# Two images prepared sooner, one class tile at the end, and the output's turns around the quads

### What does this kernel compute?

```python
# x: (8, 256, 64, 2) complex states; cls_tok: (1, 1, 256)
h = 2 * einsum(C_term, V).real                  # 8 images x 256 tokens x 256 channels
h = concat([cls_tok, h], axis=1)                # 257 tokens an image
# layer one: rotary positions, RMS norm of q and k, causal softmax, 16 heads of 16
h = h + attn(layernorm(h))
# the block behind it: n = layernorm(h)
hn = layernorm(n) * ln1_g + ln1_b               # layer two: biases, no mask
n2 = n + softmax(q @ k.T / 4) @ v @ wo + bo
hn2 = layernorm(n2) * ln2_g + ln2_b
idx = argmax(hn2 @ gate_w + gate_b)             # one of 8 experts for each token
moe = relu(hn2 @ w1[idx] + b1[idx]) @ w2[idx] + b2[idx]
out = h + (n2 + moe)
```

### Which lines change?

Five things are changed. Image two (job 1) has its sums, roots, scaling and turns three to five steps sooner, and image three (job 2) its statistics and normalisation five steps sooner. The first turn of the output (`out0`) goes ahead of the quads of its step, the second (`out1`) behind the quads of the same step. VectorE normalises behind the maxima in a step, not ahead of them. The class rows' second normalisation, residual, gate transposes and gate product take one tile where they took two. The routing's one-hots lose two casts and a product, the comparison `oh_lo` comes last, and the two products that make `oh_id` are GpSimd's.

```diff
@@ AT (both layers)
-         out0=10, out1=11, ...
+         out0=10, out1=10, ...
-MOVED = dict(stat={0: -24, 1: -22}, norm={0: -23, 1: -21}, ...
-             ... sums={0: -19}, root1={0: -18}, root2={0: -17},
-             v={0: -19, 1: -13}, scale={0: -16}, kturn={0: -15}, qturn={0: -14}, column={0: -13},
+MOVED = dict(stat={0: -24, 1: -22, 2: -15}, norm={0: -23, 1: -21, 2: -14}, ...
+             ... sums={0: -19, 1: -13}, root1={0: -18, 1: -12}, root2={0: -17, 1: -11},
+             v={0: -19, 1: -13}, scale={0: -16, 1: -9}, kturn={0: -15, 1: -8}, qturn={0: -14, 1: -7}, column={0: -13},
-EARLY = ("tokens", "k", "q", "v", "out", "kq0", "kq1", "kp", "qturn", "ec", "out1", "ck", "gateT", "gate")
-LATE = ("proj", "out0", "kturn", "qp", "on", "mx", "cq", "root1", "root2")
+EARLY = ("tokens", "k", "q", "v", "out", "kq0", "kq1", "kp", "qturn", "ec", "out0", "ck", "gateT", "gate")
+LATE = ("proj", "out1", "kturn", "qp", "on", "mx", "cq", "root1", "root2")
@@ constants
+    cols["none"] = 1 - valid
@@ new
+        def tiles_of(n):
+
+            return 1 if is_class(n) else 2
@@ pe_gate_turn, pe_gate, dve_second_out
-            for j in range(2):
+            for j in range(tiles_of(n)):
@@ act_gate
-            act.activation(gT[:, :, :].rearrange("p k q -> p (k q)"), ps[:, :], ACT.Copy)...
+            w = KC * tiles_of(n)
+            act.activation(gT[:, 0:w, :].rearrange("p k q -> p (k q)"), ps[:, 0:w * P], ACT.Copy)...
@@ pool_second (dve_second, dve_gate and the residual likewise)
-            n2 = rows[:, t:t + 2, 0:C]
+            u = tiles_of(n)
+            n2 = rows[:, t:t + u, 0:C]
...
-            pool.tensor_tensor(n2, n2, over(lnv[:, 0:C], 1, 2), ALU.mult).then_inc(r_hb, 1)
+            pool.tensor_tensor(n2, n2, over(lnv[:, 0:C], 1, u), ALU.mult).then_inc(r_hb, 1)
@@ dve_attention, order in a step
-                for n in who(s, "out1"):
-                    dve_out(dve, n, "out1")
+                for n in who(s, "out0"):
+                    dve_out(dve, n, "out0")
...
-                for n in who(s, "normx"):
-                    dve_norm_x(dve, n)
-                for n in who(s, "norm"):
-                    dve_norm(dve, n)
...
                 dve_max(dve, s)
...
-                for n in who(s, "out0"):
-                    dve_out(dve, n, "out0")
+                for n in who(s, "out1"):
+                    dve_out(dve, n, "out1")
...
                 for n in who(s, "maxima"):
                     dve_maxima(dve, n)
+                for n in who(s, "normx"):
+                    dve_norm_x(dve, n)
+                for n in who(s, "norm"):
+                    dve_norm(dve, n)
@@ dve_routing
+            dve.tensor_scalar(slot_lo[:, :], slot[:, :], P - 1, None, ALU.bitwise_and).then_inc(r_step, 1)
+            n_r[0] += 1
             step(dve.tensor_scalar(slot_hi[:, :], slot[:, :], 7, None, ALU.logical_shift_right))
-            step(dve.tensor_scalar(slot_lo[:, :], slot[:, :], P - 1, None, ALU.bitwise_and))
-            step(dve.tensor_copy(lof[:, :], slot_lo[:, :]))
-            step(dve.tensor_copy(hif[:, :], slot_hi[:, :]))
-            step(dve.tensor_tensor(oh_lo[:, :, :], over(tab("lane"), 1, TILES), over(lof[:, :], 2, P), ALU.is_equal))
-            step(dve.tensor_tensor(oh_hi[:, :, :], over(tab("slot_tile"), 1, TILES), over(hif[:, :], 2, SLOT_TILES), ALU.is_equal))
-            step(dve.tensor_tensor(oh_hi[:, :, :], oh_hi[:, :, :], over(tab("valid"), 2, SLOT_TILES), ALU.mult))
-            part = tab("part").rearrange("p (t a) -> p t a", a=2)
-            dve.tensor_tensor(oh_id[:, :, 0, :], oh_hi[:, :, :], over(part[:, :, 0], 2, SLOT_TILES), ALU.mult).then_inc(r_step, 1)
+            dve.tensor_tensor(lof[:, :], slot_lo[:, :], tab("none"), ALU.subtract).then_inc(r_step, 1)
             n_r[0] += 1
-            dve.tensor_tensor(oh_id[:, :, 1, :], oh_hi[:, :, :], over(part[:, :, 1], 2, SLOT_TILES), ALU.mult).then_inc(r_inv, 1)
-            dve.wait_ge(r_step, n_r[0])
+            step(dve.tensor_tensor(oh_hi[:, :, :], over(tab("slot_tile"), 1, TILES), over(slot_hi[:, :], 2, SLOT_TILES), ALU.is_equal))
+            dve.sem_inc(r_hi, 1)
+            dve.tensor_tensor(oh_lo[:, :, :], over(tab("lane"), 1, TILES), over(lof[:, :], 2, P), ALU.is_equal).then_inc(r_inv, 1)
+            dve.wait_ge(r_inv, 1)
@@ new, GpSimd, ahead of the gathers
+        def pool_routing(pool):
+
+            pool.wait_ge(r_hi, 1)
+            part = tab("part").rearrange("p (t a) -> p t a", a=2)
+            for a in range(2):
+                pool.tensor_tensor(oh_id[:, :, a, :], oh_hi[:, :, :], over(part[:, :, a], 2, SLOT_TILES), ALU.mult).then_inc(r_id, 1)
```

More of the change, by code:

```diff
@@ L77 @@
          scale=-13, kturn=-12, qturn=-11, column=-11, vb=-3, kcb=-2, maxima=-2, mx=-1, ec=2,
-         out0=10, out1=11, on=12, proj=16),
+         out0=10, out1=10, on=12, proj=16),
     dict(statx=-22, normx=-21, stat=-21, norm=-20, affine=-19, pre=-17, tokens=-16, kp=-15, qp=-13, v=-12, bias=-11,
          column=-11, qcb=-10, ck=-9, cq=-8, m3c=-6, vb=-3, kcb=-2, maxima=-2, mx=-1, ec=2,
-         out0=10, out1=11, otc=11, on=12, proj=13, res=14, stat3=15, norm3=16, affine3=17, gateT=21, gate=22),
+         out0=10, out1=10, otc=11, on=12, proj=13, res=14, stat3=15, norm3=16, affine3=17, gateT=21, gate=22),
 )
@@ L87 @@
 )
-MOVED = dict(stat={0: -24, 1: -22}, norm={0: -23, 1: -21}, tokens={0: -22, 1: -18}, kq0={0: -21, 1: -17},
-             kq1={0: -20, 1: -16}, cos={0: -20, 1: -13}, turn={0: -20, 1: -12}, add={0: -19, 1: -11}, sums={0: -19}, root1={0: -18}, root2={0: -17},
-             v={0: -19, 1: -13}, scale={0: -16}, kturn={0: -15}, qturn={0: -14}, column={0: -13},
+MOVED = dict(stat={0: -24, 1: -22, 2: -15}, norm={0: -23, 1: -21, 2: -14}, tokens={0: -22, 1: -18}, kq0={0: -21, 1: -17},
+             kq1={0: -20, 1: -16}, cos={0: -20, 1: -13}, turn={0: -20, 1: -12}, add={0: -19, 1: -11}, sums={0: -19, 1: -13}, root1={0: -18, 1: -12}, root2={0: -17, 1: -11},
+             v={0: -19, 1: -13}, scale={0: -16, 1: -9}, kturn={0: -15, 1: -8}, qturn={0: -14, 1: -7}, column={0: -13},
              gateT={14: 135, 15: 138}, gate={14: 136, 15: 139}, stat3={15: 134}, norm3={15: 135}, affine3={15: 136})
-EARLY = ("tokens", "k", "q", "v", "out", "kq0", "kq1", "kp", "qturn", "ec", "out1", "ck", "gateT", "gate")
-LATE = ("proj", "out0", "kturn", "qp", "on", "mx", "cq", "root1", "root2")
+EARLY = ("tokens", "k", "q", "v", "out", "kq0", "kq1", "kp", "qturn", "ec", "out0", "ck", "gateT", "gate")
+LATE = ("proj", "out1", "kturn", "qp", "on", "mx", "cq", "root1", "root2")
 def is_class(n):
@@ L162, in previous @@
     return order[at - 1] if at else None
-RZ_OF = count("out", "out1", "out0")
+RZ_OF = count("out", "out0", "out1")
 def constants():
@@ L407, in bass_vit_tower @@
         slot_lo = sb("slot_lo", [P, TILES], I32, moe)
-        hif = sb("hif", [P, TILES], F32, moe)
         lof = sb("lof", [P, TILES], F32, moe)
@@ L452, in bass_vit_tower @@
         r_step = sem("r_step"); r_cnt_ps = sem("r_cnt_ps");
-        r_ex = sem("r_ex"); r_inv = sem("r_inv");
+        r_ex = sem("r_ex"); r_hi = sem("r_hi"); r_id = sem("r_id"); r_inv = sem("r_inv");
         m_x = [sem(f"m_x{n}") for n in range(XB)]
@@ L519, in _ @@
             sp.dma_start(table[:, :], A["table"]).then_inc(in_tab, 16)
-            sp.wait_ge(filled, 1)
+            sp.wait_ge(filled, 2)
             sp.dma_start(rows_i[:, :, 2 * C:ROW], A["out_row"].unsqueeze(2), allow_slow_non_contiguous=True).then_inc(in_ln, 16)
@@ L940, in pe_attention @@
                     pe_class_keys(pe, n)
-                for n in who(s, "out1"):
-                    pe_turn_out(pe, n, 1)
+                for n in who(s, "out0"):
+                    pe_turn_out(pe, n, 0)
                 for n in who(s, "ck"):
@@ L951, in pe_attention @@
                     pe_project(pe, n)
-                for n in who(s, "out0"):
-                    pe_turn_out(pe, n, 0)
+                for n in who(s, "out1"):
+                    pe_turn_out(pe, n, 1)
                 for n in who(s, "kturn"):
@@ L973, in pe_routing @@
             pe.wait_ge(r_inv, 1)
+            pe.wait_ge(r_id, 2)
             for t in range(TILES):
@@ L1182, in act_gate @@
             ps = spot("gateT", n)
-            act.activation(gT[:, :, :].rearrange("p k q -> p (k q)"), ps[:, :], ACT.Copy).then_inc(b_done[USE["gateT", n][0]], 1)
+            w = KC * tiles_of(n)
+            act.activation(gT[:, 0:w, :].rearrange("p k q -> p (k q)"), ps[:, 0:w * P], ACT.Copy).then_inc(b_done[USE["gateT", n][0]], 1)
         def act_store(act, n):
@@ L1292, in tok_operands, with dve_norm_stats @@
             return x, lambda y: power(y, w), o, lambda t: t[:, 0:r * w].rearrange("p (r b) -> p r b", r=r)
-        def dve_norm_stats(dve, k, x, stat, mv, s_stat, s_mv):
+        def tiles_of(n):
+            return 1 if is_class(n) else 2
+        def dve_norm_stats(dve, k, x, stat, mv, s_stat, s_mv, tiles=2):
             settle(dve)
-            for j in range(2):
```

(30 more changed lines are left out.)

### Where does the old version spend its time?

How to read it: one execution, slowest core, us unless ns; L and a number is a source line. 1 busy time by engine, 2 the same in 40 slices (tenths; PEclk the granted TensorE clock), 3 DMA queues, 4 the chain that set the end, 5 groups by cost and what they waited for, 6 DMA issues and landing times.

```text
span 948.9 us, 19178 instructions
## 1 busy us (share of the span) xinstructions
PE 733.4 (77%) x7092; PEld 537.9 (57%) x7093; DVE 497.0 (52%) x1613; ACT 309.6 (33%) x502; POOL 365.1 (38%) x492
## 2 busy tenths in 40 slices
PE   0047457788899979978899889888873599899996
PEld 0037233555565656655566566565442588788885
DVE  8994556665776665454464554444024343243342
ACT  0001122334454534434444444443410333233330
POOL 6683370444555544344153443422122122222221
PEclk9999986779999989899999999999885699999999
DMA  3105610000000000000000000000009911111110
GB/s 110 56 23 146 217 47 0 1 1 2 1 2 2 1 2 1 1 1 1 2 2 23 24 2 24 23 1 24 23 23 318 348 35 52 45 51 45 39 49 1
DMA packets 31782, 42.01 MB, mean 44 GB/s; under 512 B 14003, under 2 KB 22732, under 8 KB 31440
## 3 DMA queue, kind: packets, MB, share of 16 engines
q1 hardware_dynamic: 26544, 29.29, 9.4%
q0 software_dynamic: 3072, 8.42, 3.0%
q10 hardware_dynamic: 2080, 3.15, 1.1%
HBM read 31.90 MB, written 9.99 MB: 44 GB/s over the span
## 4 chain that ended last, share of the span: by engine, by line
PE 55%; DVE 25%; DMA 7%; issue 7%; POOL 4%; ACT 2%; DVEq 0%; POOLq 0%; ACTq 0%
PE psT L805 9%; PE psT L993 6%; PE psB L1007 5%; PE psB L836 5%; DMA rows<-x_rows,idx 4%; PE psB L809 4%; DVE SJ L1419 3%; PE psB L830 3%; PE psB L718 3%; DVE NM L1423 3%; DMA out<-rows 2%; PE psB L887 2%; PE psB L706 2%; PE psT L696 2%; POOL rstd L1664 2%
## 5 line engine op out<-in xcount | busy, mean ns | idle before, releaser
L805 PE MATMUL psT<-QF,KM 32*128 32x257 f32 (+2 forms) x1024 | 152.9, 389 | 38.5 <-DVE NM L1419 27.0
L809 PE MATMUL psB<-KM,QF 32*128 32x256 f32 (+1 forms) x984 | 139.8, 403 | 2.7 <-DVE NM L1419 2.7
L1423 DVE TENSOR_REDUCE NM<-psB 128x2 f32<-128x512 f32 x128 | 82.4, 686 | 99.9 <-PE psB L809 99.9
L805 PEld LDWEIGHTS psT<-QF,KM 32*128 32x128 f32 x1024 | 80.8, 192 | 78.6 <-DVE NM L1419 37.4
L1419 DVE CUSTOM_DVE_ANT_0 SJ<-psB,tableb 128x129 bf16<-128x129 f32 x236 | 70.3, 355 | 62.2 <-PE psB L809 61.6
L993 PE MATMUL psT<-xT,rows 128*128 128x128 f32 x768 | 94.7, 284 | 0.0
L1153 ACT ACTIVATE PT<-psT 128x1028 f32<-128x1028 f32 x64 | 65.9, 1029 | 82.9 <-PE psT L816 76.5
L993 PEld LDWEIGHTS psT<-xT,rows 128*128 128x128 f32 x768 | 91.8, 199 | 1.0 <-issue 0.2
L1647 DVE TENSOR_SCALAR rows<-psT,b1t 128x128 f32<-128x128 f32 x192 | 54.2, 345 | 70.1 <-PE psT L993 70.1
L1007 PE MATMUL psB<-w,rows 128*128 x384 | 86.7, 379 | 0.0
L809 PEld LDWEIGHTS psB<-KM,QF 32*128 32x128 f32 x984 | 82.4, 193 | 6.0 <-DVE NM L1419 4.0
(11 more groups left out here) (343 smaller groups left out, 1424.5 us busy)
## 6 DMA issues: line engine op xcount, KB each, us to landing
w<-in_w SPq DMA_DIRECT2D x8, 1024.0 KB, 12.0
w1a<-in_w SPq DMA_DIRECT2D x8, 512.0 KB, 6.9
w1b<-in_w SPq DMA_DIRECT2D x8, 512.0 KB, 12.8
x_rows<-rows SPq DMA_DIRECT2D x7, 513.0 KB, 4.2
x_lane<-xs_sb ACTq DMA_DIRECT2D x32, 64.0 KB, 2.2
rows<-x_lane SPq DMA_DIRECT2D x32, 64.0 KB, 2.5
wqkv<-in_wqkv SPq DMA_DIRECT2D x2, 768.0 KB, 4.8
x_rows<-rows ACTq DMA_DIRECT2D x2, 513.0 KB, 9.8
```

Of the source, the lines that this page charges most:

```text
L805: pe.matmul(score_t_ps(n, h, i), key_of(n, h, slice(1 + i * P, 1 + (i + 1) * P)), query_of(n, h, slice(q0, T)), start=True, stop=False, sk ...
L809: mm = pe.matmul(score_ps(s, m, h, i), query_of(m, h, slice(1 + i * P, 1 + (i + 1) * P)), key_of(m, h, slice(0, 1 + (i + 1) * P) if layer_ ...
L1423: e = dve.tensor_reduce(NM[n % 2][:, :, c:c + 1], score_bank(s, h).rearrange("p (j q) -> p j q", j=2), AX, ALU.max)
```

### How fast was the old version?

| | |
|---|---|
| median of 3 runs | 949.04 us |
| profiled execution, its own time | 950.66 us |
| span in the trace | 948.9 us, mean granted clock 0.93 |
| busy: TensorE matmul, VectorE, GpSimd, ScalarE | 733.4, 497.0, 365.1, 309.6 us |
| chain that ended last: TensorE, VectorE, DMA, issue, GpSimd | 55%, 25%, 7%, 7%, 4% |
| TensorE's waits for maxima of L1419, 110 to 215 us | 12.0, 4.6 and 2.7 us, 19.3 together |
| first gather of tokens for the experts starts | 741.66 us |

### What happened to the run time?

New time over old: 0.977, so faster.

The change is faster: 927.34 us median of 4 runs (926.39 to 930.41) against 949.16, ratio 0.977 (95% interval 0.974 to 0.980), so 21.8 us are gone. The profiled execution took 927.67 us, its span is 925.9 us and its mean granted clock 0.943. Executions of one and the same kernel lay up to 14 us apart in this study, the longer ones at a lower granted clock, so differences of 3 us between medians prove little here; a run more than 1.5% above the fastest of its kernel counts as slow and is left out of the medians.

What follows compares the result with a forecast made beforehand. TensorE was taken to set the pace inside attention, and a chain of short steps on all engines the end at the experts' seam. Terms summed to 19 us, discounted to 14.5, from 949.16 to 934.5 us, range 927 to 943.

Steps and rivals of the forecast that it cites:

- the normalisation: Attention body: normalising behind the maxima shortens TensorE's waits for them, 15.0 us in all; 4 us taken as gain.
- early preparation: Before the first quads' end: image three's normalisation and image two's roots move into idle VectorE time, gaining 5 us.
- the output's turns: Layer two: quads between the two turns remove the second's 10.3 us wait for VectorE; net gain 4 us.
- the routing: Expert routing: mask product goes, two products hide on GpSimd under the comparison, small steps merge; gain 2.0 us.
- the prediction's own case for a slower kernel: Attention and experts: ScalarE wait 1 us or more per image, roots delay first maxima, gathers queue; 952 us, chance 0.05.
- the new one for ScalarE: Layer two: the first output turn follows the class keys through one bank and waits for ScalarE, estimated 0.8 us.
- The class rows' end: Seam to the experts: one tile instead of two shortens GpSimd operations, normalisation, transposes, copy and gate; gain 4.0 us.
- The prediction's discount from 19 to 14.5 us: Whole kernel: later waits take back some of the summed 19 us gain, so 14.5 us was counted on.

### Why was the prediction right, and which of its terms were not?

The forecast was 934.5 us, range 927 to 943, faster; the kernel took 927.34 against 949.16, just inside the range. The direction was right, most of the terms were not, and they erred both ways: the normalisation brought some 8 us or more beyond its 4, while early preparation, the output's turns and the routing, counted at 11 us, brought under 1 that shows. That the number still came into the range is luck.

**The main cause is that VectorE normalises behind the maxima of a step, not ahead of them.** Moved alone in the old kernel this brought 933.75 us, some 15 less (5 to 25 by its interval); put back ahead of the maxima in the new kernel it cost 12.8 us (940.1). The prediction gave it 4 us. It counted part of TensorE's waits for the maxima in the body of attention and missed three things. First, VectorE normalises only when GpSimd has made the root, so it stood 1.25 us ahead of each normalisation while finished scores lay in PSUM and TensorE waited to overwrite them. Behind the maxima that wait is 0.2 us. In the stretch of layer one that holds images two and three, TensorE's waits for the maxima fell from 11.4 to 5.9 us. Over all of layer one they were 34.3 us before and 36.9 with the normalisation put back, against 22.6 with the change and 20.2 with the normalisation moved alone (sums of the three rows of these waits). Second, these gaps took TensorE's clock with them: the granted clock over some 75 us there was 0.89, a mix of its levels of 1.2 and 2.4 GHz, and 1.00 over 72 us of the same stage after. The Trainium skill, "TensorE: Matmul & The Clock Gate", section "What's actually happening", says that activity releases the clock and idling takes it back to 1.2 GHz; the trace agrees, with 0.89 where the waits for the maxima reached 3.4 us, and 1.00 where the longest was 1.5 and, with the normalisation moved alone, 2.1. How much is the waits and how much the clock, no run separates; over like work of 93 us before and 83 after, these waits fell by 5.5 us and TensorE's busy time by 3.9 (80.4 to 76.5), so an estimate from these rows gives the waits a little over half. Third, the prediction put the waits ahead of the first exponential down to another part, early preparation; with the normalisation moved alone the first exponential came at 162.3 us in place of 171.0.

**Preparing images two and three sooner was counted at 5 us and gave none that shows.** The term rested on a normalisation of 2.42 us in the chain at 165.09 us, taken for image three's. It is image four's, which this part does not move: VectorE's timeline has image three's at 138.24 us. Putting images two and three back in their old steps cost 2.9 us in the medians, but the first exponentials came 3.0 us sooner without it (161.6 against 164.6 us). The early statistics, normalisation and roots are ahead of the first maxima in VectorE's queue: these began at 140.4 us with the early preparation and at 133.2 without, and the roots alone filled 136.2 to 140.4. The error was to take VectorE's free time there as free for the chain; the prediction's own case for a slower kernel said that image two's roots would hold up the first maxima, and that part of it came true. With the normalisation still ahead of the maxima the first exponential came at 167.1 us with early preparation and the new turns, against 171.0 before, so there it may have helped; normalising behind the maxima gives more at the same place.

**The output's turns were counted at 4 us and are worth about 0.1 us an image of layer two by the steps.** The first turn of an image's output now stands ahead of the quads and the second behind them. The wait of 1.3 us for VectorE did go, and the new one for ScalarE is 0.5 us, not 0.8. But the rest came back as waits for the maxima: with the turns alone put back TensorE waited 10.2 us at the turns and 6.6 for layer two's maxima, with the whole change 3.8 and 12.5. Quads and maxima alternate on one set of scores, and no step of images two to six of layer two is shorter than 2.67 us. In a late image the step that lost the wait went from 3.88 to 2.67 us, and the step ahead of it, which took in the first turn and its wait, from 2.87 to 4.00. In layer one, where the old order had no such wait, the step that took in a turn went from 3.61 to 4.05 us in most images. TensorE's timeline of the new kernel shows the first turn (L847), its wait, the second turn behind the quads, and then 0.73 us of idle time for the maxima:

```profile
561.12 0.66 PE L847 MATMUL psB<-table,OT 128*128 128x128 f32 x4 [0.48 <-ACT EC L1142]
...
563.00 0.66 PE L847 MATMUL psB<-table,OT 128*128 128x128 f32 x4
564.38 0.49 PE L805 MATMUL psT<-QF,KM 32*128 32x257 f32 x2 [0.73 <-DVE NM L1429]
```

With the turns put back the kernel took 932.5 us, but its layer two ran at a clock of 0.93 in the profile, so that loss is not the turns' own length. The old turns do not bring the lower clock by themselves: over the same 130 us the old kernel, the one with the normalisation moved alone and the one with class rows and routing alone all have them and stood at 0.99 to 1.00. With turns and early preparation both undone, executions at a clock of 0.948 and 0.946 took 922.9 and 925.1 us, others at 0.932 some 934.5; the whole change had 0.942 to 0.944 in all four. Whether these two parts help to keep the clock up in layer two, or four executions were lucky, stays open.

**The class rows' end was counted at 4.0 us and gave 3.4.** From the projection's sum of the last image to the class rows' gate sum it was 16.75 us before (707.34 to 724.09) and 13.35 after (692.65 to 706.00).

**The routing was counted at 2.0 us and gave 0.6.** The products moved to GpSimd were to be hidden under the comparison of 2.56 us. On GpSimd the two took 4.1 us, where VectorE had needed 1.1, and beside them the comparison took 3.33 us and the next step 0.96 in place of 0.35. They ended 0.8 us behind the comparison, and the matmul that reads both waited for them; behind an undisturbed comparison it could have started some 1.6 us sooner (an estimate from 719.27 against 715.15 and 2.56), about what the term lacks. The Trainium skill, "SBUF — State Buffer", section "Who interferes with whom", says that the two engines share a pair of SBUF ports, and that a VectorE instruction with two SBUF inputs contends with a GpSimd instruction that reads SBUF; both lengthened steps are of that kind, and the trace agrees with its 3.33 and 0.96 us. With class rows and routing alone changed the kernel took 943.5 us, 5.5 less, about as the prediction's 6.0. The experts took 4.3 us less in the profile, but that belongs to the one traced execution of the old kernel: with the old class rows and routing and the normalisation moved, they took 203.6 us, against 202.9 in the new kernel and 207.2 in the old.

**What was given back.** Layer two grew by 2.7 us, 3.0 of it in its first two images (71.9 to 74.9 us from first exponential to first exponential); with the normalisation put back they took 71.7, and in the four other kernels that normalise behind the maxima 76.5 to 79.6. So the main part costs something there. GpSimd's next work comes later, and TensorE waits for it: 4.3 us in three waits for the class column of the queries, 1.0 of it in layer two's first image. All five kernels that normalise behind the maxima have this wait (4.2 to 4.3 us), and none of the three that normalise ahead. That work also falls beside VectorE's small steps, one of which took 1.18 us in place of 0.18. The prediction's discount from 19 to 14.5 us was meant for such losses, but the normalisation brought at least three times its term.

### What carries over to other kernels?

In a queue that runs in order, work that waits for another engine belongs behind the operation that releases a scarce buffer, not ahead of it; look for it in the waits of the engine that releases, not of the one that starves. Where two engines alternate on one buffer, a wait that is removed on one side can come back on the other, so look for the shortest step that the trace shows before the wait is counted as gain. Before a row of the chain is counted for a change, check which piece of work it belongs to and that the change moves it. Ask of a small operation moved to GpSimd how long it takes there and what VectorE loses beside it, before it is called hidden.

### What did the runs show of the hardware that was not expected?

A normalisation of 128x256 took 0.40 us where GpSimd was quiet (image four's second tile in the old kernel, at 167.43 us) and 2.43 us here, the whole length of a GpSimd operation that had begun just ahead of it. VectorE's line, and then GpSimd's, in the timelines of the change:

```profile
163.61 2.43 DVE L1335 TENSOR_SCALAR hn<-rows,mv,rstd 128x256 f32<-128x256 f32 x1 [0.17 <-POOL rstd L1668]
```

```profile
163.54 2.34 POOL L1698 TENSOR_TENSOR ya<-qk,table 128x1024 f32<-128x1024 f32 x1
```

In the routing the two engines seem to have held each other off in turn. These are GpSimd's two products:

```profile
715.15 0.92 POOL L1915 TENSOR_TENSOR oh_id<-oh_hi,table 128x432 bf16<-128x432 f32 x1 [11.55 <-DVEq L1618]
716.03 3.24 POOL L1915 TENSOR_TENSOR oh_id<-oh_hi,table 128x432 bf16<-128x432 f32 x1
```

VectorE's comparison started with the first and took 0.77 us longer than in the old kernel. The second ended 0.79 us behind the comparison, and VectorE's next step, started at the comparison's end, took 0.61 us longer. All six traces with the new routing have these durations. They fit operations that each waited for the other engine's whole one, so a product by itself is estimated at 0.9 us, not at half of 4.1.

The kernel with early preparation and turns undone also spread by 1.3% between executions on one core (922.9 to 934.7 us), and the granted clock told the two groups apart (0.946 to 0.948, and 0.932).
